# Layer 0 first in a step and without split tiles, and block 0's half-turn pairs last

**Profile.** How to read it: one execution, slowest core, us unless ns; L and a number is a source line. 1 busy time by engine, 2 the same in 40 slices (tenths; PEclk the granted TensorE clock), 3 DMA queues, 4 the chain that set the end, 5 groups by cost and what they waited for, 6 DMA issues and landing times.

```text
span 2223.4 us, 24387 instructions
## 1 busy us (share of the span) xinstructions
PE 2144.3 (96%) x6536; PEld 1208.0 (54%) x6536; DVE 2019.5 (91%) x842; ACT 1298.9 (58%) x4689; POOL 1239.5 (56%) x325
## 2 busy tenths in 40 slices
PE   2999999999999999999999999999999999999999
PEld 0555555555555555555555555555555555555554
DVE  2999999999999999999999999999999999999993
ACT  1366566566566566566566566565565565565564
POOL 4366566566566566566566566566566566563000
PEclk8999999999999999999999999999999999999999
DMA  6776776776676676776766666766666766766740
GB/s 179 181 159 155 178 159 156 177 160 152 178 158 153 178 155 156 179 155 155 180 154 156 180 153 157 180 150 159 181 148 160 182 148 160 181 148 162 172 88 7
DMA packets 165073, 351.77 MB, mean 158 GB/s; under 512 B 24737, under 2 KB 86433, under 8 KB 164866
## 3 DMA queue, kind: packets, MB, share of 16 engines
q1 hardware_dynamic: 156802, 342.61, 64.2%
q0 software_dynamic: 8192, 8.40, 1.6%
HBM read 187.34 MB, written 12.59 MB: 90 GB/s over the span
## 4 chain that ended last, share of the span: by engine, by line
PE 59%; DMA 22%; DVE 13%; ACT 3%; issue 1%; SPq 1%; POOL 0%; DVEq 0%; ACTq 0%; POOLq 0%
PE out L536 56%; DMA hid<-act 21%; DVE prods L442 13%; ACT act L701 3%; PE out L598 2%; PE out L644 1%; SPq L310 1%; DMA stack<-turn_lo 0%; POOL gathered L397 0%; DMA gathered<-table,idx_now 0%; DVEq L239 0%; ACTq L700 0%; SPq L323 0%; PE out L633 0%; PE out L647 0%
## 5 line engine op out<-in xcount | busy, mean ns | idle before, releaser
L536 PE MATMUL out<-prods,w_sb 128*128 128x512 f32 (+1 forms) x3072 | 1364.8, 590 | 68.4 <-DVE prods L442 44.3
L442 DVE TENSOR_TENSOR prods<-rot,hid 128x4096 f32<-128x4096 f32 x256 | 1131.1, 4418 | 107.1 <-DMA hid<-act 104.1
L384 POOL COPY idx_now<-rows 128x4 int32 (+1 forms) x64 | 711.5, 11116 | 706.0 <-DMA xs<-gathered 690.7
L536 PEld LDWEIGHTS out<-prods,w_sb 128*128 128x128 f32 x3072 | 575.2, 191 | 723.6 <-issue 652.8
L686 ACT CAST prod_hi<-prods 128x2048 fp32r<-128x2048 f32 (+2 forms) x320 | 513.3, 1604 | 592.1 <-PE out L536 288.3
L464 DVE TENSOR_TENSOR prod_lo<-prods,prod_hi 128x2048 fp32r<-128x2048 f32 (+2 forms) x320 | 611.6, 1912 | 31.6 <-ACT prod_hi L686 31.4
L397 POOL DMA_INDIRECT gathered<-table,idx_now x256 | 527.2, 2060 | 81.1 <-issue 68.7
L536 PE MATMUL out<-prod_hi,w_hi 128*128 128x512 f32 (+1 forms) x1088 | 456.0, 495 | 0.0
L536 PE MATMUL out<-prod_hi,w_lo 128*128 128x512 f32 (+1 forms) x1088 | 340.1, 389 | 0.0
L536 PE MATMUL out<-prod_lo,w_hi 128*128 128x512 f32 (+1 forms) x1088 | 339.5, 388 | 0.0
L723 ACT ACTIVATE out<-out,b_sb 128x64 f32<-128x64 f32 x1024 | 295.0, 291 | 13.2 <-PE out L536 8.4
(11 more groups left out here) (38 smaller groups left out, 125.5 us busy)
## 6 DMA issues: line engine op xcount, KB each, us to landing
rot<-xs SPq DMA_DIRECT2D x256, 512.0 KB, 6.5
hid<-act SPq DMA_DIRECT2D x128, 512.0 KB, 7.9
hid<-act SPq DMA_DIRECT2D x256, 256.0 KB, 7.6
base<-xs SPq DMA_DIRECT2D x64, 512.0 KB, 6.6
xs<-gathered SPq DMA_DIRECT2D x64, 128.0 KB, 6.1
stack<-turn_hi SPq DMA_DIRECT2D x128, 64.0 KB, 2.5
stack<-turn_lo SPq DMA_DIRECT2D x128, 64.0 KB, 2.5
gathered<-table,idx_now POOLq DMA_INDIRECT x256, 5.5
```

The source lines that it names most:

```text
L384: nc.gpsimd.tensor_copy(idx_now[g][:, :], rows[:, bass.ds(k * 4, 4)]).then_inc(idx_ready, 1)
L442: nc.vector.tensor_tensor(out_ap, tiles[:, :, :].rearrange("p (a t) n -> p a t n", a=2), factor.to_broadcast([P, NT, N]).rearrange("p (a t ...
L536: return nc.tensor.matmul(acc[:, at_col:at_col + z.shape[-1]], w, z, start=start, stop=stop)
```

**Starting point.**

| what | value |
| --- | --- |
| time, median of 3 runs | 2226.84 us (2224.74 to 2228.61) |
| profiled execution: its own time | 2225.2 us |
| profiled execution: its span | 2223.4 us, granted clock 0.994 |
| TensorE matmul busy | 2144.3 us (96%) |
| VectorE busy | 2019.5 us (91%) |
| ScalarE busy | 1298.9 us (58%) |
| mean share of the DMA engines by the main queue | 64.2% |
| fp32 matmuls' idle time before them (L536) | 68.4 us, of it 44.3 us ended by the products of L442 |
| VectorE's idle time before the products (L442) | 107.1 us, of it 104.1 us ended by the DMA of the hidden rows |

**Task.**

```python
e = jnp.stack([tbl_0[ids[:, 0]], ..., tbl_31[ids[:, 31]]], axis=1)      # (1024, 32, 64)

def _cin_layer(h, x0, W, b):
    z = jnp.einsum('bhd,bmd->bhmd', h, x0).reshape(bsz, H * M, d)
    out = jnp.einsum('bcd,oc->bod', z, W) + b[None, :, None]
    return jax.nn.relu(out)

out0 = _cin_layer(e, e, W0, b0)                  # 32 x 32 pairs -> 128
next_hidden, direct0 = out0[:, :64, :], out0[:, 64:, :]
direct1 = _cin_layer(next_hidden, e, W1, b1)     # 64 x 32 pairs -> 128
z = jnp.sum(jnp.concatenate([direct0, direct1], axis=1), axis=-1)
h = jnp.concatenate([z, dense_ctx], axis=1)
h = jnp.maximum(h @ W_top1 + b_top1, 0.0)
h = jnp.maximum(h @ W_top2 + b_top2, 0.0)
y = h @ W_top3
```

**Patch.** Layer 0 moves from the second place in a step to the first, and all four of its tiles are multiplied in fp32; its high and low parts, and those of its weights, go. So the split counters count layer-1 units only, (1, 3) is split in full (4 banks for 3.5), and `relu0` waits for layer 0's plain tiles. The half-turn pair moves with layer 0; the pooling on ScalarE is shared out anew over a step's places. In block 0 the half-turn operands are loaded behind two of the four rotated tiles, TensorE takes the half-turn pair last, and the second stack is copied ahead of the first hidden rows.

```diff
-FULL_STEP = [(1, 0), (0, 0), (1, 1), (1, 2), (1, 3)]
+FULL_STEP = [(0, 0), (1, 0), (1, 1), (1, 2), (1, 3)]
 LAST_STEP = [(1, 0), (1, 1), (1, 2), (1, 3)]
-TURN_AT = 1
+TURN_AT = 0
-SPLIT_COLS = {(0, 0): 1 * BANK, (1, 0): 4 * BANK, (1, 1): 4 * BANK, (1, 2): 4 * BANK, (1, 3): 7 * BANK // 2}
+NSPLIT = NT - SPLIT_FROM
+def split_index(k, h):
+    return k * UNITS1 + h
+def split_slot(c, h):
+    return split_index(c, h) % RING
+def splits_through(k, pos, order):
+    if pos < 0:
+        return splits_through(k - 1, pos + US, FULL_STEP)
+    return k * UNITS1 + sum(x[0] for x in order[:pos + 1])
...
-            load_rots(0, None)
+            load_rots(0, None, (0, 1))
             load_turn(0, None)
+            load_rots(0, None, (2, 3))
             store(1, None)
...
-            spread_hidden(0, None)
             load_turn(2, None)
             copy_stack(1, None)
+            spread_hidden(0, None)
...
-            def room(index):
-                wait(dve, whole_used, index - RING + 1)
-                wait(dve, lo_ready, index - SRING + 1)
+            def room(k, pos, order):
+                wait(dve, whole_used, unit_index(k, pos) - RING + 1)
+                wait(dve, lo_ready, splits_through(k, pos - SRING, order))
...
-            layer0_product(0, 0, 0, 0, None)
+            layer0_product(True, 0, 0, 0, None, (0,))
             make_turn(0, None)
-            low_part(0, 0, 0, (0, 0))
+            layer0_product(True, 0, 0, 0, None, (2,))
             low_turn(0, None)
...
-                    if before:
-                        low_part(index - 1, before[1], before[2], before[0])
-                    before = x, slot, sslot
+                    if to_split:
+                        low_part(*to_split)
+                    to_split = (k, x[1], split_slot(c, x[1]), sslot) if x[0] == 1 else None
...
+            def whole_tiles(tiles, w, acc, start, stop):
+                for t, tile in enumerate(tiles):
+                    for h in range(HALVES):
+                        mm = add_up(acc, h, w[:, t, :], tile[:, h * BANK:(h + 1) * BANK],
+                                    start=start and t == 0, stop=stop and t == len(tiles) - 1)
+                return mm
+            def layer0_of_block0():
+                tiles = layer0_tiles(0, 0)
+                pe.wait_ge(opening_ready, 1)
+                whole_tiles(tiles[:SPLIT_FROM], w0_sb, out0, True, False)
+                pe.wait_ge(prod_ready, 1)
+                whole_tiles(tiles[SPLIT_FROM:], w0_sb[:, SPLIT_FROM:, :], out0, False, False).then_inc(whole_used, 1)
+                turn_pairs(0, start=False, stop=True)
+            def layer0_part(k, index, slot, sslot):
+                turn_pairs(k)
+                pe.wait_ge(prod_ready, index + 1)
+                whole_tiles(layer0_tiles(slot, sslot), w0_sb, out0, False, True).then_inc(whole_used, 1)
...
                     if x[0] == 0:
-                        turn_pairs(k + 1)
-                    whole_part(x, index, slot, sslot, acc)
-                    if before:
-                        split_part(before[0], index - 1, before[2], before[3], before[1])
-                    before = x, acc, slot, sslot
+                        layer0_part(k + 1, index, slot, sslot)
+                    else:
+                        if x == (1, 0):
+                            wait(pe, sums1_ready, k - 1)
+                        whole_part(x[1], index, slot, out1[b])
+                    if to_split:
+                        split_part(*to_split)
+                    to_split = (k, x[1], split_slot(c, x[1]), out1[b]) if x[0] == 1 else None
...
-                act.wait_ge(prod_used, summed)
+                act.wait_ge(whole_used, summed)
...
-            POOL1_AT = {1: (0, 8), 3: (8, 12), 4: (12, BS)}
+            POOL1_AT = {1: (0, 7), 3: (7, 10), 4: (10, BS)}
             RELU0_AT = 2
-            POOL0_AT = {2: (0, 6), 3: (6, 11), 4: (11, BS)}
+            POOL0_AT = {2: (0, 5), 3: (5, 10), 4: (10, BS)}
...
-                    high_part(unit_index(k, pos), slot, sslot, x)
+                    if x[0] == 1:
+                        high_part(k, x[1], unit_index(k, pos), split_slot(c, x[1]), sslot)
```

More of the change, by code:

```diff
@@ L41 @@
 CN = N // CG
-FULL_STEP = [(1, 0), (0, 0), (1, 1), (1, 2), (1, 3)]
+FULL_STEP = [(0, 0), (1, 0), (1, 1), (1, 2), (1, 3)]
 LAST_STEP = [(1, 0), (1, 1), (1, 2), (1, 3)]
 L0_POS = FULL_STEP.index((0, 0))
-TURN_AT = 1
+TURN_AT = 0
 TOP1_AT, TOP2_AT = 2, 3
 SPLIT_FROM = 2
-SPLIT_COLS = {(0, 0): 1 * BANK, (1, 0): 4 * BANK, (1, 1): 4 * BANK, (1, 2): 4 * BANK, (1, 3): 7 * BANK // 2}
-def split_tiles(layer):
-    return max(-(-cols // N) for unit, cols in SPLIT_COLS.items() if unit[0] == layer)
+NSPLIT = NT - SPLIT_FROM
 def unit_index(k, pos):
@@ L140, in build_tower @@
         w1_sb = sb("w1_sb", [P, NHT, NT, O])
[L141 to L144, removed]
+        w1_hi = sb("w1_hi", [P, NHT, NSPLIT, O], f32r)
+        w1_lo = sb("w1_lo", [P, NHT, NSPLIT, O], f32r)
         w_turn = sb("w_turn", [4 * HALFTURN, O])
@@ L185, in build_tower @@
         w1_ready = sem("w1_ready")
-        w0_hi_ready = sem("w0_hi_ready")
         w1_hi_ready = sem("w1_hi_ready")
@@ L285, in load_base, with load_rots @@
                 sp.dma_start(base[:, 0, :], src).then_inc(base_loaded, 16)
-            def load_rots(c, j):
+            def load_rots(c, j, tiles=range(NT)):
                 k, r, b, nth = at(c, j), c % ROTS, c % 2, nth_of(c, j, 2)
@@ L292, in load_rots @@
                 sp.wait_ge(store_done[b], nth * 32)
[L293 to L296, removed]
+                for t in tiles:
+                    load_rot(k, r, t, (head_loaded, tail_loaded)[t // 2])
             def spread_hidden(c, j):
@@ L428, in low_turn, with product @@
                                         ALU.subtract).then_inc(turn_lo_ready, 1)
-            def room(index):
-                wait(dve, whole_used, index - RING + 1)
-                wait(dve, lo_ready, index - SRING + 1)
-            def product(index, slot, sslot, factor, tiles):
-                room(index)
+            def room(k, pos, order):
+                wait(dve, whole_used, unit_index(k, pos) - RING + 1)
+                wait(dve, lo_ready, splits_through(k, pos - SRING, order))
+            def product(k, pos, order, slot, sslot, factor, tiles):
+                room(k, pos, order)
                 whole, split = whole_prod[slot], split_prod[sslot]
@@ L444, in product, with layer0_product @@
                                         ALU.mult).then_inc(prod_ready, 1)
-            def layer0_product(index, slot, sslot, c, j):
+            def layer0_product(first_block, slot, sslot, c, j, tiles=(0, 2)):
                 k, r, nth = at(c, j), c % ROTS, nth_of(c, j, ROTS)
-                room(index)
+                if not first_block:
+                    room(k - 1, L0_POS, FULL_STEP)
                 dve.wait_ge(base_loaded, (k + 1) * 16)
-                for first, dst, loaded, dmas in ((0, whole_prod[slot], head_loaded, HEAD_DMAS),
-                                                 (2, split_prod[sslot], tail_loaded, TAIL_DMAS)):
+                for first in tiles:
+                    dst, loaded, dmas = ((whole_prod[slot], head_loaded, HEAD_DMAS),
+                                         (split_prod[sslot], tail_loaded, TAIL_DMAS))[first // 2]
                     dve.wait_ge(loaded[r], nth * dmas * 16)
@@ L455, in layer0_product, with low_part @@
                                                 base[:, 0:1, :].to_broadcast([P, 2, N]), ALU.mult)
-                    if isinstance(index, int) and index == 0 and first == 0:
+                    if first_block and first == 0:
                         a.then_inc(opening_ready, 1)
[L458 to L465, removed]
+                if tiles[-1] == 2:
+                    a.then_inc(prod_ready, 1)
+            def low_part(k, h, vslot, sslot):
+                dve.wait_ge(hi_ready, split_index(k, h) + 1)
+                nc.vector.tensor_tensor(prod_lo[vslot][:, :], split_prod[sslot].rearrange("p t n -> p (t n)"),
+                                        prod_hi[vslot][:, :].bitcast(fp32), ALU.subtract).then_inc(lo_ready, 1)
             dve.wait_ge(w0_in, 16 * 6)
@@ L480, in _ @@
                                     w_turn_hi[half:2 * half, :].bitcast(fp32), ALU.subtract).then_inc(w0_ready, 1)
-            dve.wait_ge(w0_hi_ready, 1)
-            nc.vector.tensor_tensor(w0_lo[:, 0, :, :], w0_sb[:, SPLIT_FROM:SPLIT_FROM + split_tiles(0), :],
-                                    w0_hi[:, 0, :, :].bitcast(fp32), ALU.subtract).then_inc(w0_ready, 1)
             dve.wait_ge(w1_hi_ready, 1)
-            nc.vector.tensor_tensor(w1_lo[:, :, :, :], w1_sb[:, :, SPLIT_FROM:SPLIT_FROM + split_tiles(1), :],
+            nc.vector.tensor_tensor(w1_lo[:, :, :, :], w1_sb[:, :, SPLIT_FROM:NT, :],
                                     w1_hi[:, :, :, :].bitcast(fp32), ALU.subtract).then_inc(w1_ready, 1)
-            layer0_product(0, 0, 0, 0, None)
```

(84 more changed lines are left out.)

**Estimate beforehand.** The prediction took a closed loop through the hidden rows, not a full TensorE, to bound the step. Opening it, less plain-tile cost and pooling stall, saves 30 us over 63 steps, plus 9 us at the start: 2188 us, range 2172 to 2206.

**After the run.** Faster: a run takes 2.3% less time than it did.

| what | before | after |
| --- | --- | --- |
| time, median | 2226.84 us | 2176.44 us (2175.25 to 2176.62, 4 runs) |
| ratio to before | | 0.9773, 95% interval 0.9756 to 0.979 |
| profiled execution's span | 2223.4 us | 2174.8 us, granted clock 0.997 |
| TensorE matmul busy | 2144.3 us (96%) | 2130.5 us (98%) |
| VectorE busy | 2019.5 us (91%) | 1992.7 us (92%) |

The account below looks back on a forecast made before the run.

Parts of the forecast that it names:

- a closed loop of waits: Mid-run step: layer 0's matmuls, relu, spread of hidden rows, first product, matmuls again; about 0.75 us of each step is waiting.
- The rival: Mid-run step: the cast and subtraction for layer 0's split part, on ScalarE and VectorE, set the step; no chance given.
- Plain for split matmuls: TensorE: half a plain tile replaces three split matmuls, 0.88 against 0.68 us per whole bank, some 0.1 us net a step.
- The wait of the half-turn pair for the pooling: End of step: ScalarE's tail of about 6.2 us, starting 0.3 us late, against 6.3 us of matmuls; 0.15 us stall allowed.
- The strongest way to the other side: ScalarE's pooling tail comes later than read; 0.8 us of stall beyond the tie loses the gain; slower given 0.09.
- The 2245 us given for 1.2 us of stall a step: Predicted time of about 2245 us if the late pooling tail stalls each step by 1.2 us.
- the gain per step: Mid-run step: to come to about 33.0 us, saving 0.47 us; over 63 steps, 30 us.
- TensorE's work in a step before: Estimated 32.7 us a step, at 0.44 us per fp32 instruction and 0.23 us per split one.
- the start: Matmuls run ahead of the first half-turn pair, and block 1's layer 0 fills the first spread wait: about 9 us.

**Why the prediction was right, and which terms were mis-sized.**

The forecast was 2188 us, from 2172 to 2206 us; the time is 2176.44 us, with 50.4 us gained where about 39 us had been worked out.

**The main cause: a closed loop of waits is opened.** The prediction read the step before as a loop (layer 0's matmuls, relu, spread of the hidden rows by DMA, first product, matmuls again) in which TensorE, busy 96%, waited some 0.75 us per step. That held. With nothing but layer 0 moved to the front (and the second stack copied earlier in block 0), its split work kept, a step fell from 33.37 to 32.59 us, 0.78 us, or 47.5 us over the 61 steps measured. The rest of the change takes 11.7 us of them back, as said below. A second relu added to the kernel before lengthened each step by 0.975 us; added to the kernel after, it changed a step from 32.785 to 32.75 us. The rival, that ScalarE's and VectorE's work for the split part set the step, is refuted by the first of these runs.

**The two halves of the change are not added up.** Plain layer 0 in its old place also opens the loop (32.69 us a step): the relu then no longer waits for split matmuls that come one unit later. So the gain is to be credited to the loop and not to either edit. With layer 0 moved to the front alone the kernel took 2169.49 us, 7 us less than with the whole change, although block 0's new order was not in it.

**Plain for split matmuls: a small cost, as said.** The prediction put it at 0.1 us a step. Of layer 0's eight banks of 512 columns the kernel before split only one; the change makes that bank plain and splits half a bank more in the last layer-1 unit. The step bound by TensorE is 32.59 us with the split bank and 32.65 us without it (the whole change with the pooling shared out as before), 0.06 us more. In the trace after, a layer-1 unit of four plain and twelve split matmuls takes 6.24 us and two split ones 0.47 us, which leaves 0.86 us for a plain one, against 0.70 us for three split ones. The Trainium skill, "FP8 and Floating Point Precision", section "TensorE Precision Notes", has a true fp32 matmul take four passes through the array. The Trainium skill, "TensorE: Matmul & The Clock Gate", section "Wait — 56ns, not 53.3ns?", has 215.7 ns from one 512-column matmul to the next at 2.4 GHz; four of these give 0.863 us as an estimate. The trace agrees for the plain matmul, at a granted clock of 1.00. A split one takes 0.233 us in it, more than the 215.7 ns, and there the measurement decides.

**The wait of the half-turn pair for the pooling: as said.** The prediction set a tail of 6.2 us on ScalarE, started 0.3 us late, against 6.3 us of matmuls, and allowed 0.15 us of stall. The tail took 6.25 us, started 0.20 us late, against 6.24 us; with it made shorter by three pieces the step fell from 32.785 to 32.653 us, 0.13 us a step or some 8 us in all. The strongest way to the other side, a pooling tail that starts late, did not come about: the matmuls released the cast, and ScalarE had idled 1.64 us by then. (The 2245 us given for 1.2 us of stall a step do not follow from the forecast's own terms: 63 such steps cost 76 us against some 48 us gained without any stall, which makes about 2254 us.)

**Mis-sized: the gain per step, 0.47 us for 0.587 us.** Two readings were off, and partly cancel, which was luck. TensorE's work in a step before was put at 32.7 us, from two stretches divided into fp32 and split instructions; it is 32.59 us. (The shorter stretch was taken to hold one split matmul of half width; the timeline shows three.) With the 0.04 us too much for the plain tiles and a sum rounded up, the step after was put at 33.0 us and is 32.785 us. On the other side, the step before was read from one step, 33.5 us, where the steps ran from 33.0 to 33.6 us, on average 33.37 us. The balance is 0.12 us a step, about 7 us.

**Mis-sized: the start, 9 us for 12.3 us.** The prediction named two parts: block 0's matmuls that no longer stand behind its half-turn pair, and layer 0 of block 1, which fills the wait for the first spread rows. Block 0's order was worth 4.7 us: the third half-turn pair came at 85.05 us with block 0 as before and at 80.37 us with the whole change. The other 7.6 us need layer 0 at the front. With all of the change but that, the third pair came at 94.14 us for 98.84 us before, which is block 0's 4.7 us and nothing more, and TensorE still stood idle ahead of the first layer-1 unit, before and in this run:

```profile
57.95 6.68 PE L536 MATMUL out<-prods,w_sb 128*128 128x512 f32 x8 [13.22 <-DVE prods L442]
...
55.30 6.26 PE L536 MATMUL out<-prods,w_sb 128*128 128x512 f32 x8 [15.73 <-DVE prods L450]
```

With layer 0 moved to the front alone the third pair came at 85.72 us, 7.0 us earlier than before once the 6.16 us of matmuls are taken off that a step had ahead of the pair and now has behind it, and no such idle stretch is left. Part of this is TensorE's clock: from 46 to 57 us, mostly this idle stretch, the granted clock was 0.54 before, close to the 1.2 GHz level, and from 57 to 66 us 0.61, so that the eight instructions behind the stretch took 6.68 us where eight of the same kind took 3.70 us in the next step. After the change it was 1.00, the 2.4 GHz level, from 57 us on. How much of the 7.6 us is the clock was not separated.

The terms close: in a step 0.78 us from the loop, less 0.06 us for plain tiles and 0.13 us for the pooling, is 0.59 us; 61 of them and 12.3 us at the start and 0.4 us at the end are 48.6 us between the two spans. Each of the three terms of the step is a difference of two measured steps in a row of kernels, so that they close is no further check.

**What to carry to other kernels.**

An engine at 96% busy can still be held back by a loop of waits: divide the trace at one instruction that comes once a step, add up the engine's work between two of them, and look whether the chain leaves that engine in every step. Here either of two edits opened the loop by putting enough work between its ends, and together they gave no more; so test a loop by adding a known cost inside it, and see whether the step grows by that cost. After opening it, look for the next wait, since here the new order put one instruction right behind a pooling tail that had been off the path, and a different share of that pooling gave 8 us more. And measure the parts of a change alone: here the new order without the rest was 7 us faster than the whole.

**What was not expected of the hardware.**

A wait can hide behind the modelled end of a matmul. In the kernel before, the row of the first layer-1 unit of a step shows 0.63 us idle:

```profile
1025.84 0.63 PE L536 MATMUL out<-prod_hi,w_lo 128*128 128x512 f32 x2
1027.09 3.70 PE L536 MATMUL out<-prods,w_sb 128*128 128x512 f32 x8 [0.63 <-DVE prods L442]
```

From start to start it is 1.25 us, for 0.46 us where nothing waits: 0.79 us, which is what opening the loop gave back. After the change the half-turn pair waited 0.13 us in the step shown, and 0.09 us on average in the steps of ordinary length, with no idle time shown; only the start-to-start distances (0.69 us, and 0.56 us with the shorter tail) gave it away.

Nine steps after the change, every sixth one, were longer by 0.3 us (33.04 us for 32.74 us), in step with the six steps that the loop's body holds, and the chain then went through ScalarE's cast and pooling. The cast started no later in them, 0.20 us behind the plain matmuls as in the others; the time was lost in the middle of the tail, between the last layer-1 pooling piece and the copy of its sums (an ordinary step, then a longer one):

```profile
1028.36 0.23 ACT L709 ACTIVATION_READ_ACCUMULATOR out<-out,b_sb 128x1 f32 x1
1028.71 0.20 ACT L714 COPY pooled<-sums 128x16 f32 x1
...
1061.13 0.23 ACT L709 ACTIVATION_READ_ACCUMULATOR out<-out,b_sb 128x1 f32 x1
1061.74 0.20 ACT L714 COPY pooled<-sums 128x16 f32 x1 [0.39 <-ACT out L709]
```

That is 0.12 us and 0.38 us. With the second relu, and with the shorter tail, neither this gap nor the longer steps are there. What makes the gap in just these steps was not tried and stays open.
